# A scan kernel with an expert layer: gates by one tanh, and the table sessions moved inside the chunks

### Which function is being tuned?

```python
x = x + _L0_conv_ref(_ln_c(x), ...)
t = _to_tokens(x)
t = t + _L0_ffn_ref(_ln_t(t), ...)
...
# in the branch (mamba):
xc = jax.nn.silu(jnp.transpose(xt + b_conv[None, :, None], (0, 2, 1)))
x_dbl = xc @ W_xproj.T
dt = jax.nn.softplus(x_dbl[..., :RK] @ W_dt.T + b_dt)
Bm = x_dbl[..., RK:RK + NS]
Cm = x_dbl[..., RK + NS:]
A = -jnp.exp(A_log)
a = jnp.exp(dt[..., None] * A)
bx = dt[..., None] * Bm[:, :, None, :] * xc[..., None]
...
h = a_t * h + b_t
y = jnp.einsum('bdn,bn->bd', h, c_t)
...
y = jnp.swapaxes(ys, 0, 1) + xc * D_par
y = y * jax.nn.silu(z)
return y @ W_outp.T
...
# behind it: layernorm, fc1, exact gelu, fc2, skip; W_out, batch norm, silu
yn = layernorm(ym, g_norm1, b_norm1)
yn = jax.nn.gelu(yn @ W_fc1.T + b_fc1, approximate=False) @ W_fc2.T + b_fc2
ym = yn + skip_scale * xs
...
return jax.nn.silu(y)
...
# the experts:
for e in range(E):
    h = jax.nn.gelu(tokens @ w1[e] + b1[e], approximate=False)
    y = h @ w2[e] + b2[e]
    out = out + combine[:, e:e + 1] * y
```

### What does the change do?

The two silu gates were Exp, a cap, Ln and Exp again; they become one Tanh, as x * sigmoid(x) = (x/2) * (1 + tanh(x/2)), with the halves folded into the weights. Tanh is run from the gelu's table, so gates and gelus share sessions; the fc1 gelus move from the chunk ends to unit 11, and there are seven sessions in a round where there were six. The conv output and dt's projection of a chunk are made at the end of the chunk before, the softplus in its units 0 to 4 and no longer 3 to 7. D*x is added on TensorE by a diagonal matrix. Branch, head norm and tail norm move to other units.

```diff
-LATE_SLOTS = [2, 3, 4, 5, 9, 10, 11, 12, 13, 14]
-WEIGH_SLOTS = [5, 6, 7, 8]
-EARLY_SLOTS = [3, 4, 5, 6, 7, 9, 10, 11]
-EARLY_GELU = {8: (0, 1), 12: (2, 3)}
-LATE_GELU = {11: (4, 5)}
+LATE_SLOTS = [1, 2, 3, 4, 5, 6, 8, 9, 10, 11, 12, 13]
+WEIGH_SLOTS = [5, 6, 9, 10]
+EARLY_SLOTS = [2, 3, 4, 5, 6, 8, 9, 10]
+GATE_AT = {0: 11, 1: 7, 2: 6, 3: 6}
+FORWARD_AT = 11
+EARLY_GELU = {(2, 6): (0, 1), (3, 6): (2, 3)}
+LATE_GELU = {(3, 10): (4, 5), (3, 14): (6, 7)}
...
-                        pe.wait_ge(*after("yd", i, (c - 1) % CH))
+                        pe.wait_ge(*after("yg", i, (c - 1) % CH))
+                        mm(py[:], diag_s[:], xcs[:, c % 2, :], start=True, stop=False)
...
+                        if late and c in (0, 2) and u == FORWARD_AT:
+                            pe.wait_ge(*after("yn_aff", i, c))
+                            for hh in range(2):
+                                for m in range(2):
+                                    to_act(c, ("F", hh, m), [(wf1_s[:, hh, m * P:m * P + P], yn[:])])
...
-                        if late and u == {1: 0, 3: 1}.get(c):
-                            pe.wait_ge(*after("ga_evac", i, (c - 1, ("F", 1, 1))))
-                            pe.wait_ge(*gd_free(i, (c, "fc2")))
+                        if late and c in (0, 2) and u == 14:
+                            pe.wait_ge(*after("ga_evac", i, (c, ("F", 1, 1))))
+                            pe.wait_ge(*gd_free(i, (c + 1, "fc2")))
...
-                        if on(prep(c), i) and u == 2:
-                            pe.wait_ge(*after("xc", i, c))
-                            to_act(c, "DT", [(wdt_s[:], xcs[:, par, :])])
...
+                        if on(prep_in(c), i) and u == 14:
+                            pe.wait_ge(*after("xc", i, c))
+                            to_act(c, "DT", [(wdt_s[:], xcs[:, c % 2, :])])
...
-                    if late and c in (0, 2):
-                        pe.wait_ge(*after("yn_aff", i, c))
-                        for hh in range(2):
-                            for m in range(2):
-                                to_act(c, ("F", hh, m), [(wf1_s[:, hh, m * P:m * P + P], yn[:])])
-                            if c == 0 and hh == 0 and on(0, i):
-                                reduce(c, 3)
...
-                            f(ge[:], za[:], ACT.Exp, scale=-1.0).then_inc(sem["neg_exp"], 1)
...
-                            f(ge[:], ge[:], ACT.Ln, bias=col("one")).then_inc(sem["ln_g"], 1)
...
-                            f(ge[:], ge[:], ACT.Exp, scale=-1.0).then_inc(sem["gate"], 1)
...
+                        gates, forward = on(prep_in(c), i) and u == GATE_AT[c], late and c in (0, 2) and u == FORWARD_AT
+                        tail_gate = c == 1 and on(1, i) and u == GATE_AT[c]
+                        early = EARLY_GELU.get((c, u), ()) if on(1, i) else ()
+                        after_early = LATE_GELU.get((c, u), ()) if on(1, i) else ()
+                        if gates or forward or tail_gate or early or after_early:
+                            act.preload_act_table_set("gelu_and_others")
+                            if tail_gate:
+                                act.wait_ge(*after("ga_evac", i, (1, "wout1")))
+                                f(eo, oc, ACT.Tanh).then_inc(sem["gate_o"], 1)
+                            if gates:
+                                act.wait_ge(*after("ga_evac", i, (c, "Z")))
+                                f(ge[:], za[:], ACT.Tanh).then_inc(sem["gate"], 1)
+                            if forward:
+                                for hh in range(2):
+                                    for m in range(2):
+                                        f(gl[:, hh, m, :], full(c, ("F", hh, m)), ACT.Gelu, bias=col("b_fc1", m)).then_inc(sem["ga_evac"], 1)
+                            gelus(2, early, "early_gelu")
+                            gelus(3, after_early, "late_gelu")
                             act.preload_act_table_set("natural_log_exp_and_others")
...
-                                ts(ge[:], ge[:], EXP_CAP, None, ALU.min).then_inc(sem["cap"], 1)
+                                dve.wait_ge(*after("gate", i, c))
+                                dve.wait_ge(*after("reduced", i, (c, 0)))
+                                stt(xcs[:, c % 2, :], ge[:, 1, :], 1.0, acc, ALU.add, ALU.mult).then_inc(sem["xc"], 1)
...
-                            stt(yg[:, (c - 1) % 2, :], xcs[:, (c - 1) % 2, :], col("D"), py[:], ALU.mult, ALU.add).then_inc(sem["yd"], 1)
+                            tt(yg[:, was, :], zs[:, was, :], py[:], ALU.mult).then_inc(sem["yg"], 1)
...
-                                ts(eo, eo, EXP_CAP, None, ALU.min).then_inc(sem["cap_o"], 1)
-                            if u == 11:
+                            if u == 9:
                                 dve.wait_ge(*after("gate_o", i, 0))
-                                tt(oc, oc, eo, ALU.mult).then_inc(sem["o"], 1)
+                                stt(oc, eo, 1.0, oc, ALU.add, ALU.mult).then_inc(sem["o"], 1)
...
-                                tt(xcs[:, par, :], acc, ge[:, 1, :], ALU.mult).then_inc(sem["xc"], 1)
...
-                            tt(yg[:, was, :], yg[:, was, :], zs[:, was, :], ALU.mult).then_inc(sem["yg"], 1)
...
-                                tt(zs[:, par, :], zc, ge[:, 0, :], ALU.mult).then_inc(sem["zs"], 1)
-                            if u == 7:
+                                tt(zs[:, par, :], zc, ge[:, 0, :], ALU.mult).then_inc(sem["zg"], 1)
+                                pool.wait_ge(*after("zg", i, c))
+                                tt(zs[:, par, :], zs[:, par, :], zc, ALU.add).then_inc(sem["zs"], 1)
+                            if u == 4:
                                 pool.wait_ge(*after("dt", i, c))
                                 tt(v2[:, 1, :], v2[:, 0, :], xcs[:, par, :], ALU.mult).then_inc(sem["dtx"], 1)
```

More of the change, by code:

```diff
@@ L49 @@
 HEAD_SCALE = (1.0 + LN_EPS) ** -0.5
-EXP_CAP = 2.0 ** 60
 SMALL = dict(b_conv=1, b_dt=1, D=1, g=KT, b=KT, g1=1, b1=1, b_fc1=2, b_fc2=1, skip=1,
              bn_g=KT, bn_b=KT, bn_mean=KT, bn_var=KT, moe_b1=NE * 2, A_log=UNITS,
-             A=UNITS, g_head=KT, bn_s=KT, bn_t=KT, bn_ns=KT, bn_nt=KT, bn_v=KT, one=1, eps=1, head_add=1)
+             A=UNITS, g_head=KT, bn_s=KT, bn_t=KT, bn_v=KT, one=1, eps=1, head_add=1)
 LOADED = sum(list(SMALL.values())[:16])
@@ L93 @@
 _late = [(n, e, m) for e in range(4, 8) for n, m in (("h", 0), ("h", 1), ("bc", 0))]
[L95 to L98, removed]
+GA_ORDER = {0: ["outp", "var", "X", "Z", "B", "C"] + _fc1 + ["DT"],
+            1: ["hmean", "wout0", "wout1", "X", "Z", "hvar", "B", "C", "mean", "DT", "tvar"],
+            2: ["router", _early[0], "outp"] + _early[1:3] + ["var", _early[3], "X", "Z", _early[4], "B", "C"] + _early[5:] + _fc1 + ["combT", "DT"],
+            3: _late[:5] + ["X", "Z", _late[5], "B", "C"] + _late[6:] + ["DT"]}
 def _ga_lag(c, n):
-    if n in ("DT", "B", "C"):
+    if n in ("B", "C"):
         return prep(c)
-    if n in ("X", "Z"):
+    if n in ("X", "Z", "DT"):
         return prep_in(c)
@@ L119 @@
     reduced=_four, ga_full=_ga, gd_full=_gd,
-    ga_evac=_ga, exp=_exp, saved=_saved, neg_exp=_prep_in, ln_g=_prep_in, gate=_prep_in,
-    ln_o=[(0, 1)], gate_o=[(0, 1)], rstd=_pairs, rstd_h=[(0, -1)], rstd_t=[(0, 1)], sp_exp=_prep, sp_ln=_prep,
+    ga_evac=_ga, exp=_exp, saved=_saved, gate=_prep_in,
+    gate_o=[(0, 1)], rstd=_pairs, rstd_h=[(0, -1)], rstd_t=[(0, 1)], sp_exp=_prep, sp_ln=_prep,
     yn_aff=_pairs, skip_in=[(0, 0), (1, 0)], tail_sq=[(0, 1)], head_sq=[(0, -1)],
@@ L241, in build @@
         v2 = sb("v2", [P, 2, T])
+        ev, v = v2[:, 0, :], v2[:, 1, :]
         dd = sb("dd", [P, SLOTS, 2, T])
@@ L342, in one @@
                     for u in range(SLOTS):
+                        if c == 2 and u == 6:
+                            store(1)
                         if u == 6:
-                            if c == 2:
-                                store(1)
                             if on(prep(c), i):
@@ L380, in reduce @@
                     if k == 0:
-                        pe.wait_ge(*after("yd", i, (c - 1) % CH))
+                        pe.wait_ge(*after("yg", i, (c - 1) % CH))
+                        mm(py[:], diag_s[:], xcs[:, c % 2, :], start=True, stop=False)
                     for q in range(4):
                         n = c * UNITS + 4 * k + q
-                        ins = mm(py[32 * q:32 * q + 32, :], red_s[:, k, :], hy[:, n % RING, :], start=(k == 0), stop=(k == 3))
+                        ins = mm(py[32 * q:32 * q + 32, :], red_s[:, k, :], hy[:, n % RING, :], start=False, stop=(k == 3))
                     ins.then_inc(sem["reduced"], 1)
@@ L452, in one @@
                             to_dve(2, ("bc", e), [(sele_s[:, e, :], combT[:])])
-                        if late and u == {0: 4, 2: 11}.get(c):
+                        if late and c in (0, 2) and u == 3:
                             pe.wait_ge(*after("yg", i, 3 if c == 0 else 1))
@@ L459, in one @@
```

(127 more changed lines are left out.)

64 lines of the change are left out of this document (28 added, 36 removed).

### What does the profiler show before the change?

The page is one execution under the profiler, slowest core; times in us unless marked ns, Lnnn a source line. Parts: engine busy times, 40 slices in busy tenths (PEclk is TensorE's granted clock), DMA queues, the critical chain, the costliest instruction groups (busy, mean ns, idle before and its releaser), DMA issues. The chain is left out here.

```text
span 6675.2 us, 52285 instructions
## 1 busy us (share of the span) xinstructions
PE 5025.9 (75%) x13442; PEld 1727.2 (26%) x13442; DVE 5197.7 (78%) x5688; ACT 4424.4 (66%) x7083; POOL 3353.9 (50%) x2532
## 2 busy tenths in 40 slices
PE   3577777777777777777777777777777777777778
PEld 1122222222222222222222222222222222222223
DVE  4787788787788788878877877877887878777782
ACT  3566666666667676667666676766676666666664
POOL 2555555544555555555545455545555555554550
PEclk7688888898888988888888888988888988888889
DMA  5866767766766676776667677667667667666670
GB/s 155 207 176 184 188 182 187 188 181 171 193 185 182 185 190 177 187 189 186 176 178 190 185 187 192 180 180 195 183 184 188 185 173 195 184 179 177 180 197 16
DMA packets 365988, 1200.63 MB, mean 180 GB/s; under 512 B 69056, under 2 KB 70112, under 8 KB 365432
## 3 DMA queue, kind: packets, MB, share of 16 engines
q1 hardware_dynamic: 365688, 1197.29, 67.3%
HBM read 1113.13 MB, written 83.89 MB: 179 GB/s over the span
## 5 line engine op out<-in xcount | busy, mean ns | idle before, releaser
L978 POOL TENSOR_TENSOR dd<-dd,bs 128x512 f32<-128x512 f32 x2048 | 2694.9, 1327 | 2189.1 <-DMA dd<-spill 2184.0
L823 DVE TENSOR_TENSOR_SCAN pa<-pa,state,dd 128x512 f32<-128x512 f32 x2048 | 2582.2, 1279 | 738.2 <-ACT pa L598 696.9
L598 ACT ACTIVATE pa<-dd,small_s 128x512 f32<-128x512 f32 x2048 | 1383.9, 686 | 268.4 <-DMA dd<-spill 235.8
L792 DVE TENSOR_TENSOR hy<-pa,cs 128x1024 f32<-128x1024 f32 x1024 | 1246.4, 1217 | 20.0
L393 PE MATMUL ga<-tn_s,w_s 128*128 128x512 f32 x2048 | 1076.7, 656 | 74.2 <-ACT za L674 53.8
L413 PE MATMUL gd<-hc,w_s 128*128 128x512 f32 x2048 | 1000.8, 621 | 9.9 <-DVE hc L829 9.8
L385 PE MATMUL py<-hy,red_s 128*32 128x512 f32 x4096 | 627.7, 689 | 296.6 <-DVE hy L792 296.6
L588 ACT ACTIVATE state<-pa 128x2 f32<-128x2 f32 x1024 | 170.6, 167 | 826.1 <-DVE hy L792 824.4
L393 PE MATMUL ga<-xs_s,wx_s 128*128 128x512 f32 x1024 | 509.5, 643 | 75.9 <-ACT rs L559 40.4
L393 PEld LDWEIGHTS ga<-tn_s,w_s 128*128 128x128 f32 x2048 | 386.1, 203 | 689.9 <-issue 420.7
L413 PEld LDWEIGHTS gd<-hc,w_s 128*128 128x128 f32 x2048 | 384.3, 196 | 586.3 <-issue 551.6
(11 more groups left out here) (134 smaller groups left out, 6281.6 us busy)
## 6 DMA issues: line engine op xcount, KB each, us to landing
dd<-spill SPq DMA_DIRECT2D x2048, 384.0 KB, 5.6
dd<-spill SPq DMA_DIRECT2D x2048, 128.0 KB, 6.9
spill<-v SPq DMA_DIRECT2D x128, 512.0 KB
xn_s<-in_x SPq DMA_DIRECT2D x32, 512.0 KB, 12.2
x_s<-in_x SPq DMA_DIRECT2D x32, 512.0 KB, 10.8
out_y<-fin_s SPq DMA_DIRECT2D x64, 256.0 KB, 5.3
w_s<-in_w SPq DMA_DIRECT2D x2, 2048.0 KB
hy<-in_taps SPq DMA_DIRECT2D x1, 256.0 KB
```

The lines of the kernel that those rows point to most:

```text
L598: f(pa[:, u % 4, :], dd[:, u % SLOTS, 0, :], ACT.Exp, scale=col("A", group(u)[2])).then_inc(sem["exp"], 1)
L792: tt(hy[:, at:at + 2, :], pa[:, 2 * j % 4:2 * j % 4 + 2, :], cs[:, c % 2, :].unsqueeze(1).to_broadcast([P, 2, T]), ALU.mult).then_inc(sem[ ...
L823: nc.vector.tensor_tensor_scan(pa[:, u % 4, :], pa[:, u % 4, :], dd[:, u % SLOTS, 1, :], state_at(n if i % PER_IMAGE else None), ALU.mult, ...
L978: tt(at, at, bs[:, c % 2, :], ALU.mult).then_inc(sem["bx"], 1)
```

### What were the times without the change?

| | before |
|---|---|
| median of 3 runs | 6673.19 us |
| profiled execution | 6676.99 us, span 6675.2 us |
| mean granted TensorE clock | 0.872 |
| TensorE (PE) busy | 5025.9 us (75%) |
| VectorE (DVE) busy | 5197.7 us (78%) |
| ScalarE (ACT) busy | 4424.4 us (66%) |
| GpSimd (POOL) busy | 3353.9 us (50%) |
| DMA queue q1, share of 16 engines | 67.3% |

### What was predicted before the run?

VectorE was taken as nearest its limit, 5197.7 us busy of 6675.2. Savings of 126.9 + 226.0 + 61.6 = 415 us plus perhaps 150 of scan wait make 565; a third returns, leaving about 380: 6,290 us, range 6,090 to 6,480.

### Faster or slower?

About level: a run takes 0.23% more time than it did.

The changed kernel took 6685.04 us, the median of 20 runs, against 6671.59 us for 20 runs of the kernel before: a ratio of 1.0023, 95% interval 1.0013 to 1.0032. The forecast of 6,290 us was wrong; nearly nothing moved, and that little the other way.

A forecast was written before the change was run, and what follows sets the result against it.

The forecast's parts named there:

- the 380 of the forecast: Whole kernel: about 380 us saved, left of 565 us after about a third comes back as new waits.
- 64 more loads, 82 us of ScalarE: ScalarE: seven table sessions per tile where six were, 64 more loads at 1283 ns, 82 us against the savings.
- a third of 565 us to come back: New waits on sessions inside chunks and on TensorE's order: about a third of the 565 us saved returns.
- The waits at the chunk ends go: VectorE's fc2 wait behind the branch's forward sessions at chunk ends, 226.0 us in all, should nearly vanish.
- The 61.6 us in front of the tail's gate product: VectorE's wait before the tail's gate product, 61.6 us, should nearly vanish.
- The caps go for certain, 126.9 us: VectorE: the caps for the branch's gates are removed for certain, 126.9 us, at no extra pass.
- The diagonal should be hidden: TensorE, 75% busy: the D diagonal adds 128 matmuls, which should be hidden.
- The rival of the forecast: Seven sessions inside chunks each stall the scan 5.75 us: 1,288 us of scan waits, 6,850 us; chance of slower 0.08.

### Why the forecast of 6,290 us was wrong

**The main cause.** A round works on one tile, in four chunks of 16 scans (units), and each scan of VectorE waits for a decay, an exponential that ScalarE makes for it. What the change saves comes back on ScalarE's sessions inside the chunks, in two ways. First the table loads: with them left out (gelu and tanh replaced by passes of the same shape), the kernel before took 6363.4 us and the changed one 6159.7 us; with the loads the two took 6671.6 and 6685.0 us. So the loads cost some 311 us before and 520 us after, 209 us more. There are more of them (460 for 390, 590 for 500 us of ScalarE), and leaving them out gave back more of their time (88% for 62%; the granted TensorE clock rose in both cases, by 0.022 and 0.016, and its part was not separated). Nearly all of the 209 us lie in chunk 3, where three sessions stand instead of two: there the loads add 7.5 us to a round, and 1.2 us before. Second, what stands in one place with a session, which is read from the traces and was not tried by itself in chunk 2: without any loads the change is worth some 200 us and not the 380 of the forecast. Chunk 2 is the chunk that grew, from 45.7 to 52.2 us a round with no load in either kernel. Its projections X and Z, the tanh and two gelus now stand between two decays, and VectorE waits 6.31 us for the top-k's small exponential behind them (9.01 us with the loads), where the kernel before waited 1.6 us for it in all.

Both meet in chunk 3's session at unit 6. With that session dissolved (its gelus run in chunk 2's later session, its gate in chunk 3's next one, so six sessions in a round instead of seven), the kernel took 0.9774 of the time before, 166 us less than with seven.

**"64 more loads, 82 us of ScalarE", and a third of 565 us to come back.** This was the step that failed. The forecast took the loads for busy time of an engine that is 62 to 66% busy, and expected only a third of the savings, 188 us, to come back as new waits. The count was nearly right (70 loads, 90 us), the price wrong: together the loads cost 209 us more than before, and 593 us of new waits came up at VectorE (against them went, beside the waits that the forecast had named, some 200 us of others). A session stops more than ScalarE. In chunk 2 ScalarE made no decay from 3006.45 to 3018.89 us; VectorE waited 9.01 us, and TensorE 3.02 us, because ScalarE also empties the two PSUM banks that TensorE's projections go through. The Trainium skill, "ScalarE: Activation LUTs", section "What ACT_TABLE_LOAD costs", gives about 1283 ns for the load and about 1380 ns of drain with every switch. The trace agrees on the load (1283 ns) and shows no such drain here: the load begins 0.02 us behind the pass before it, and the next pass 0.01 us behind the load.

**"The waits at the chunk ends go."** Right in direction and size where it was read from one wait: the wait for fc2 fell from 226.0 to 2.1 us, the scan's wait from 738.2 to 596.8 us. But the 593 us came up at five other consumers of VectorE, among them 281.4 us for the small exponential of the top-k and 183.6 us (65.8 before) for the experts' sum. The 61.6 us in front of the tail's gate product did not go: 71.3 us.

**"The caps go for certain, 126.9 us."** They went, but VectorE's busy time fell by 25.1 us only (5197.7 to 5172.6), since other passes took longer. The subtraction in the softplus, unchanged in shape (two SBUF inputs of 128x512), went from a mean of 870 to 1293 ns, 54 us in all. The two rows of VectorE below are the same pass; GpSimd's rows beside them show that it worked through the first, and was idle from 3104.09 to 3106.01 us, through the second:

```profile
3047.37 1.64 DVE L884 TENSOR_TENSOR za<-v,za 128x512 f32<-128x512 f32 x1
...
3104.41 0.69 DVE L884 TENSOR_TENSOR za<-v,za 128x512 f32<-128x512 f32 x1
```

```profile
3047.01 3.12 POOL L956 TENSOR_TENSOR dd<-dd,bs 128x512 f32<-128x512 f32 x2
...
3106.01 1.26 POOL L956 TENSOR_TENSOR dd<-dd,bs 128x512 f32<-128x512 f32 x1 [1.93 <-DMA dd<-spill]
```

The Trainium skill, "SBUF — State Buffer", section "Who interferes with whom", says that a VectorE instruction with two SBUF inputs contends with a GpSimd instruction that reads SBUF, and that one of them blocks. The trace agrees: 1.64 us beside GpSimd's work, 0.69 us without, while the scan, which has an input in PSUM, stayed at 1279 ns. That the busy time came back by this alone was not tried.

**"The diagonal should be hidden."** The matmuls that add D*x are 132.6 us of TensorE; without them the kernel took 0.9940 of the time before, so about 55 us were on the path.

**The rival of the forecast** (each session inside a chunk stalls the scan by 5.75 us, 6,850 us) had the mechanism and overstated the size: the two sessions at unit 6 cost VectorE 9.0 and 9.1 us a round, the others at most 4.1 us in the mean. VectorE's waits for decays and for the top-k exponential came to 863 us in all, where the rival had 1,288 us.

**What did not explain it.** That too few decays were ready in chunk 3: with one more made ahead of the sessions the kernel took 1.0010 of the time before, and VectorE waited 10.58 us there for TensorE instead. That the two sessions stood one unit too soon: one unit later the kernel took 1.0133. How chunk 2's 57.3 us divide between ScalarE and TensorE stays open: of its wait of 9.01 us, 2.70 us went with the loads, and ScalarE itself waits 2.75 us there for TensorE's X, but neither TensorE's share nor the place of the top-k exponential was changed by itself.

### What carries over to other kernels?

Count a table session by what stands still while it runs, not by ScalarE's busy share: here it also held the PSUM banks that the in-order TensorE needs, and leaving the loads out gave back 88% of their time. Count with it all that stands in the same gap between two decays: without the loads 6.3 of 9.0 us of the wait stayed. So merge sessions before moving them; one fewer in a round, with its gate and gelus in other sessions, was worth 2.5%, while two of them one unit later cost 1.1%. When a wait is taken away in a pipeline of in-order engines that wait for one another, look for the next wait on the same engine before counting it as saved.

### What did the runs show of the hardware?

The same pass on VectorE, two SBUF inputs of 128x512, took 0.69 us with GpSimd idle and 1.64 us beside GpSimd's products. Tanh ran in one session with gelu with no load between them: 1.06 us for 128x1024, as one Exp pass took before (1.04 us).
